# Turning the routed activation with VectorE block transposes in a mixture-of-experts tail

## The chip, the cores and the metric

One Trainium2 chip; the kernel runs on one of its cores. The time is device microseconds (us) of one launch. Everything is float32.

## The reference, cut to what matters

The kernel computes one transformer-like layer on 4 x 256 tokens with 256 channels: a bidirectional decayed scan, a gated linear recurrence, a second bidirectional scan, and then a feed-forward part with 2 shared experts and 8 routed ones, of which each token takes two. The change touches the routed experts alone:

```
scores = sigmoid(x @ w_router.T)                 # 1024 tokens, 8 experts
topk_w, topk_i = top_k(scores, 2); topk_w /= sum(topk_w)
gate = silu(x @ wg[e].T)                         # 256 -> 640
up   = x @ wu[e].T                               # 256 -> 640
out += topk_w * ((gate * up) @ wd[e].T)          # 640 -> 256
```

## The kernel before, in words

Up to about 176 us the kernel runs the scans, the shared experts and the router. The router gives each (token, choice) pair a slot; the slots are sorted by expert and padded so that a tile of 128 slots belongs to one expert. POOL scatters the token rows to their slots in memory (L423). There are always 23 tiles (`NTILES`), and the rest of the kernel is a loop over them, software-pipelined over five engines that meet at semaphores. All weights lie in SBUF by then.

For tile t the work is:

- SP loads the tile's 128 rows of 260 numbers (L355) into one of two buffers. It waits until tile t-2 has been transposed (`s_xt_done`) and its weights column has been formed (`s_w_done`).
- TensorE turns the rows, two 128 x 128 transposes (`slot_x`, L1103); ScalarE copies them to SBUF (L607).
- TensorE forms gate and up, 128 x 1280 (`gate_up`, L1114, 12 matmul instructions: three column blocks by two halves of the contraction, each recorded as two). Gate is ready after the second column block.
- ScalarE applies Silu to the gate (L613); VectorE multiplies it with up into `GA`, 128 x 640 (L940).
- TensorE turns `GA`, five 128 x 128 transposes into PSUM (`act_t`, L1123), and ScalarE copies the 128 x 640 result into `GAT` (L617).
- TensorE multiplies with the down weights (`down`, L1130, ten matmul instructions of 256 columns).
- VectorE weights the result (L947) and casts the token indices (L948, which raises `s_y_done`); POOL adds the rows to the output by an indirect DMA (L432), one at a time: each waits until the one before has landed (`s_acc`).

Each engine has its own fixed order. TensorE's in iteration t is `slot_x(t+1)`, `act_t(t-1)`, `gate_up(t)`, `down(t-1)`. So the transposes of `GA` and their copy lie behind the multiply of the tile before and ahead of a long `gate_up`. VectorE's order is `weights(t)` (L929, L931, L933: three one-column operations), `gate_up(t)` (L940), `weighted(t-1)` (L947, L948). ScalarE's is `act_t(t-1)` (the copy), `slot_x(t+1)` (the copy), `silu(t)`. The steady part is written as loops of two tiles on each engine. After the last `gate_up`, TensorE runs `down(21)`, `act_t(22)` and `down(22)`.

TensorE's warm-up matmuls (L1037, L1080) stand ahead of stages in which it has waited, in the early part.

Of the kernel before, what the change touches and what calls it, by code (L numbers as in the profile page):

```python
# [19 lines left out]
ALU = mybir.AluOpType  # L20
# [6 lines left out]
P = 128  # L27
B, T, C = 4, 256, 256
TD = 64
E, NSH, I = 8, 2, 640  # L30
# [4 lines left out]
IC = I // P  # L35
GU = 2 * I
WCOLS = CC * GU + IC * C
DOWN = CC * GU
NTILES = 2 * TT + E - 1
NPAD = NTILES + 1  # L40
SEG = T + 1
W1 = CC * SEG + 1
BEFORE_PROJECT = 6
BEFORE_BETA = 8
# [7 lines left out]
def build(nc, ctx, xT, fT_d, params, winT, wgateT, wrT, wall, slots, out):  # L52
    def sem(name):
        return ctx.enter_context(nc.semaphore(name))
# [113 lines left out]
    s_xt_done = sem("xt_done")  # L168
# [2 lines left out]
    s_up_done = sem("up_done")  # L171
    s_sg_done = sem("sg_done")
    s_ga_done = sem("ga_done")
    s_at_done = sem("at_done")
    s_att_done = sem("att_done")
    s_dn_done = sem("dn_done")
    s_y_done = sem("y_done")
# [1 line left out]
    s_w_done = sem("w_done")  # L179
    s_acc = sem("acc")  # L180
    s_tokc = sem("tokc")
    s_turn = sem("turn")

    def sb(name, shape, dt=F32):
        return ctx.enter_context(nc.sbuf_tensor("sb_" + name, shape, dt))
# [75 lines left out]
    def carve(region, at, n):  # L261
        a = at[0]
        at[0] += n
        return region[:, a:a + n]
# [19 lines left out]
    dead = WE[:, E, :]  # L284
    SG = carve(dead, used2, I)
    GA = carve(dead, used2, I)
    GAT = carve(dead, used2, I)
    YB = carve(dead, used2, 2 * C).rearrange("p (b n) -> p b n", b=2)

    def data(w1):  # L290
# [20 lines left out]
    def _(sp):  # L311
# [35 lines left out]
            sp.dma_start(XS[:, t, :], tiles[:, t, :]).then_inc(xs[t], 16)  # L347
        sp.wait_ge(s_base, B)
        sp.dma_start(out_v[:, B - 1, :, :], BASE[:, :, :]).then_inc(s_out_stored, 16)
        with sp.Fori(1, NPAD // 2) as h:  # L350
            for p in range(2):
                t = sp.snap(2 * h + p)
                sp.wait_ge(s_xt_done, t - 1)
                sp.wait_ge(s_w_done, t - 1)
                sp.dma_start(XS[:, p:p + 1, :], tiles[:, bass.ds(t, 1), :]).then_inc(xs[p], 16)  # L355

    @block.gpsimd
    def _(pool):
# [67 lines left out]
        def accumulate(t, p, first=False):  # L426
            pool.wait_ge(s_y_done, t + 1)
            if not first:
                pool.wait_ge(s_acc, 16 * t)
            pool.sem_inc(s_turn, 1)  # L430
            pool.wait_ge(s_out_stored, 16 * (B + 1))
            g.indirect_dma_start(out, bass.IndirectOffsetOnAxis(TI[:, p:p + 1], axis=0), YB[:, p, :],  # L432
                                 None, compute_op=ALU.add).then_inc(s_acc, 16)

        accumulate(0, 0, first=True)
        with pool.Fori(0, NTILES // 2) as h:
            for k in range(2):
                accumulate(2 * h + (1 + k), (1 + k) % 2)
        pool.wait_ge(s_acc, 16 * NTILES)

    def tokens(tile, n):
# [11 lines left out]
    def _(act):  # L453
# [148 lines left out]

        def slot_x(t, p):
            act.wait_ge(s_xt_done, t + 1)
            act.wait_ge(s_at_done, t - 1)
# [3 lines left out]
        def silu(t, p, first):  # L609
            act.wait_ge(s_gate_done, t + 1)  # L610
            if not first:
# [11 lines left out]
        silu(0, 0, True)  # L623
        with act.Fori(0, NTILES // 2) as h:
            for k in range(2):
                t = act.snap(2 * h + (1 + k))
                p = (1 + k) % 2
                act_t(t - 1)
                slot_x(t + 1, 1 - p)
                silu(t, p, False)  # L630
        act_t(NTILES - 1)

    @block.vector
    def _(dve):
# [287 lines left out]

        xs = (s_xs_a, s_xs_b)

        def weights(t, p, loads):

            dve.wait_ge(xs[p], loads)
            c1 = (slice(t, t + 1) if isinstance(t, int) else bass.ds(t, 1))
            v.tensor_scalar(WM[:, c1], XS[:, p, C:C + 1], EJF[:, c1], XS[:, p, C + 2:C + 3], ALU.is_equal,  # L929
                            ALU.mult).then_inc(s_w0_done, 1)  # L930
            v.tensor_copy(TK[:, c1], XS[:, p, C + 3:C + 4])  # L931
            dve.wait_ge(s_w0_done, t + 1)
            v.tensor_tensor(WT[:, c1], WM[:, c1], XS[:, p, C + 1:C + 2], ALU.add).then_inc(s_w_done, 1)  # L933

        def gate_up(t, p, first):
            dve.wait_ge(s_sg_done, t + 1)
            dve.wait_ge(s_up_done, t + 1)
            if not first:
# [3 lines left out]
        def weighted(t, p, wait_acc):  # L942
            dve.wait_ge(s_dn_done, t + 1)
            if wait_acc:
                dve.wait_ge(s_acc, 16 * (t - 1))
            c1 = (slice(t, t + 1) if isinstance(t, int) else bass.ds(t, 1))
            v.tensor_scalar(YB[:, p, :], psGU[p][:, GU:GU + C], WT[:, c1], None, ALU.mult)  # L947
            v.tensor_copy(TI[:, p:p + 1], TK[:, c1]).then_inc(s_y_done, 1)  # L948

        weights(0, 0, 16)  # L950
        gate_up(0, 0, True)

        for t in (1, 2):
            weights(t, t % 2, 16 * (t // 2 + 1))
            gate_up(t, t % 2, False)
            weighted(t - 1, (t - 1) % 2, False)
        with dve.Fori(1, NTILES // 2) as h:
            for k in range(2):
                t = dve.snap(2 * h + (1 + k))
                p = (1 + k) % 2  # L960

                weights(t, p, (h + (1 + k)) * 16)
                gate_up(t, p, False)
                weighted(t - 1, 1 - p, True)
        weighted(NTILES - 1, (NTILES - 1) % 2, True)

    @block.tensor
    def _(pe):
# [124 lines left out]
        wflat = WE[:, :, :].rearrange("p e n -> p (e n)")  # L1093

        def expert(t):
            c1 = (slice(t, t + 1) if isinstance(t, int) else bass.ds(t, 1))
            return pe.value_load(EJI[0:1, c1], min_val=0, max_val=E - 1)

        def slot_x(t, p, loads):
            pe.wait_ge(xs[p], loads)  # L1100
# [5 lines left out]
        def gate_up(t, p, wait_y):  # L1106
            e = expert(t)
            pe.wait_ge(s_xst_done, t + 1)
            for b0 in range(0, GU, 512):
                if b0 == 1024 and wait_y:  # L1110
                    pe.wait_ge(s_y_done, t - 1)
                n = min(512, GU - b0)
                for hc in range(CC):
                    last = mm(psGU[p][:, b0:b0 + n], XST[:, p, hc, :], wflat[:, bass.ds(e * WCOLS + (hc * GU + b0), n)],  # L1114
                              start=(hc == 0), stop=(hc == CC - 1))
                if b0 == 512:
                    last.then_inc(s_gate_done, 1)
            last.then_inc(s_up_done, 1)

        def act_t(t):  # L1120
            pe.wait_ge(s_ga_done, t + 1)
            for ic in range(IC):
                last = nc.tensor.transpose(psA[:, ic * P:(ic + 1) * P], GA[:, ic * P:(ic + 1) * P], IDENT[:, :])  # L1123
            last.then_inc(s_at_done, 1)

        def down(t, p):
            e = expert(t)
            pe.wait_ge(s_att_done, t + 1)
            for ic in range(IC):
                last = mm(psGU[p][:, GU:GU + C], GAT[:, ic * P:(ic + 1) * P],  # L1130
                          wflat[:, bass.ds(e * WCOLS + (DOWN + ic * C), C)], start=(ic == 0), stop=(ic == IC - 1))
            last.then_inc(s_dn_done, 1)

        pe.wait_ge(s_act_done, B * NSH * IC)
        gate_up(0, 0, False)
        pe.wait_ge(s_base, B)
        pe.wait_ge(s_xst_done, 2)
        for t in (1, 2):
            slot_x(t + 1, (t + 1) % 2, 16 * ((t + 1) // 2 + 1))
            act_t(t - 1)  # L1140
            gate_up(t, t % 2, t == 2)
            down(t - 1, (t - 1) % 2)
        with pe.Fori(1, NTILES // 2) as h:
            for k in range(2):
                t = pe.snap(2 * h + (1 + k))
                p = (1 + k) % 2

                slot_x(t + 1, 1 - p, (h + 2) * 16)
                act_t(t - 1)
                gate_up(t, p, True)  # L1150
                down(t - 1, 1 - p)
        act_t(NTILES - 1)
        down(NTILES - 1, (NTILES - 1) % 2)


# [46 lines left out]
```

## Time and profile before

| | |
|---|---|
| median of 3 runs | 361.18 us (361.09 to 364.83) |
| the profiled execution | 361.75 us, of which the traced span is 360.0 us |
| granted TensorE clock, mean | 0.976 |
| PE busy | 311.9 us, 87% |
| PE weight loads busy | 235.5 us, 65% |
| DVE (VectorE) busy | 187.7 us, 52% |
| ACT (ScalarE) busy | 127.3 us, 35% |
| POOL busy | 69.7 us, 19% |

A busy share is taken over the whole span, over stages with different limits; the stage from 180 us on is the one that the change touches, so its own rows are what counts. In a row of the timeline the first number is the start, the second the duration, and the square bracket says how long the engine had been idle and what ended that. "x5" says that five instructions are merged in one row. A granted clock of 1.00 is 2.4 GHz and one of 0.50 is 1.2 GHz.

### The profile page before, as it was taken

The page shows a single profiled execution, that of the slowest core. Times are in us where ns is not written, and L with a number is a line of the kernel's source. Part 1 is how long each engine was busy: PE and PEld are TensorE (multiplying, and loading weights), DVE is VectorE, ACT ScalarE, POOL GpSimd, SP SyncE. Part 2 cuts the span into 40 slices and gives each one's busy share as a digit, 9 for nine tenths or more (in the row PEclk, how much of TensorE's full clock was granted, in tenths as well). Part 3 has the DMA queues.
Part 4 walks back from the last instruction along what each step waited for, and adds up shares of the span by engine and source line. Part 5 has one row for each costly group of instructions (what it writes and reads, how often), then busy time and mean ns, then how long its engine had stood idle before and what let it go on. Part 6 is the DMA issues. An engine that isn't in the chain of part 4 may idle for free.

```text
span 360.0 us, 4708 instructions
## 1 busy us (share of the span) xinstructions
PE 311.9 (87%) x1337; PEld 235.5 (65%) x1338; DVE 187.7 (52%) x428; ACT 127.3 (35%) x234; POOL 69.7 (19%) x82
## 2 busy tenths in 40 slices
PE   0363959998998898899989999999999999999980
PEld 0242848876877687788846676667766776677660
DVE  5989889888999899684011123212222222122220
ACT  6043735865676567112041212221222222222210
POOL 5815000000000000057401111311131113111221
PEclk9996998999999999999999999999999999999996
DMA  8999930000000002995311311231123112321121
GB/s 257 441 338 366 426 163 0 0 31 0 0 0 29 0 1 92 391 375 212 103 46 30 46 29 29 42 46 30 29 42 45 30 29 34 50 33 29 29 24 20
DMA packets 15356, 35.28 MB, mean 98 GB/s; under 512 B 1649, under 2 KB 13041, under 8 KB 14065
## 3 DMA queue, kind: packets, MB, share of 16 engines
q1 hardware_dynamic: 11120, 29.86, 23.2%
q0 software_dynamic: 4080, 5.15, 9.4%
q10 hardware_dynamic: 144, 0.14, 0.3%
q8 instruction: 5, 0.08, 0.1%
q14 instruction: 7, 0.05, 0.0%
HBM read 25.62 MB, written 9.52 MB: 98 GB/s over the span
## 4 chain that ended last, share of the span: by engine, by line
PE 49%; DVE 24%; issue 8%; POOL 8%; ACT 6%; DMA 3%; DVEq 0%; ACTq 0%; SPq 0%; POOLq 0%
PE ps L1114 28%; PE ps L1130 13%; POOL slots L423 4%; DVE sb_weights L685 4%; DVE sb_weights L688 4%; PE ps L1123 3%; PE ps L1018 2%; DVE sb_weights L697 2%; DVE sb_gate_times_tanh L761 1%; PE ps L1103 1%; DVE sb_weights L718 1%; DVE sb_weights L702 1%; ACT L491 1%; ACT sb_z_first L493 1%; ACT sb_z_first L491 1%
## 5 line engine op out<-in xcount | busy, mean ns | idle before, releaser
L1114 PE MATMUL ps<-sb_weights,sb_slot_x_t 128*128 x276 | 102.8, 522 | 0.8 <-ACT sb_slot_x_t L621 0.7
L1114 PEld LDWEIGHTS ps<-sb_weights,sb_slot_x_t 128*128 128x128 f32 x276 | 50.7, 190 | 46.3 <-issue 45.2
L1018 PE MATMUL ps<-sb_x_t,sb_weights 128*128 128x256 f32 x320 | 73.0, 387 | 7.5 <-DVE sb_shared_act L767 7.5
L1018 PEld LDWEIGHTS ps<-sb_x_t,sb_weights 128*128 128x128 f32 x320 | 61.4, 194 | 17.3 <-DVE sb_shared_act L767 9.1
L940 DVE TENSOR_TENSOR sb_weights<-sb_weights,ps 128x640 f32<-128x640 f32 x23 | 18.9, 821 | 91.9 <-PE ps L1114 91.9
L432 POOL DMA_INDIRECT out<-sb_weights,sb_slot_token_idx x23 | 35.8, 1555 | 142.0 <-DVE sb_slot_token_idx L948 139.1
L1130 PE MATMUL ps<-sb_weights 128*128 x230 | 53.5, 380 | 0.9 <-ACT sb_weights L617 0.9
L1130 PEld LDWEIGHTS ps<-sb_weights 128*128 128x128 f32 x230 | 43.7, 190 | 6.9 <-issue 1.1
L1029 PE MATMUL ps<-sb_weights,sb_shared_act 128*128 128x256 f32 x160 | 37.0, 384 | 4.2 <-DVE sb_shared_act L767 4.2
L423 POOL DMA_INDIRECT slots<-sb_x_rows,sb_slot_idx x16 | 15.6, 977 | 128.6 <-DVE sb_slot_idx L909 124.0
L617 ACT COPY sb_weights<-ps 128x640 f32<-128x640 f32 x23 | 15.9, 692 | 69.5 <-PE ps L1123 69.5
L1029 PEld LDWEIGHTS ps<-sb_weights,sb_shared_act 128*128 128x128 f32 x160 | 29.9, 190 | 10.3 <-DVE sb_shared_act L767 6.6
L613 ACT ACTIVATE sb_weights<-ps 128x640 f32<-128x640 f32 x23 | 16.2, 703 | 56.9 <-PE ps L1114 56.9
L1037 PE MATMUL ps<-sb_weights,sb_ident 128*128 128x256 f32 x28 | 9.8, 523 | 23.2 <-DVE sb_weights L708 15.1
L947 DVE TENSOR_SCALAR sb_weights<-ps,sb_slot_weight 128x256 f32<-128x256 f32 x23 | 11.1, 484 | 34.5 <-PE ps L1130 34.5
L543 ACT ACTIVATE sb_tanh_gate<-ps 128x256 f32<-128x256 f32 x40 | 14.4, 377 | 34.3 <-PE ps L1018 17.7
L1037 PEld LDWEIGHTS ps<-sb_weights,sb_ident 128*128 128x128 f32 x28 | 7.5, 277 | 24.7 <-issue 14.8
L761 DVE SCALAR_TENSOR_TENSOR sb_gate_times_tanh<-sb_tanh_gate,ps 128x256 f32<-128x256 f32 x40 | 16.5, 413 | 4.9 <-ACT sb_tanh_gate L543 4.9
L688 DVE TENSOR_TENSOR_SCAN sb_weights<-sb_weights 128x515 f32<-128x515 f32 x16 | 18.8, 1216 | 0.4
L685 DVE TENSOR_TENSOR_SCAN sb_weights<-sb_weights 128x515 f32<-128x515 f32 x16 | 18.7, 1209 | 0.0
L767 DVE TENSOR_TENSOR sb_shared_act<-sb_gate_times_tanh,ps 128x256 f32<-128x256 f32 x40 | 16.8, 419 | 1.1
L1123 PE MATMUL ps<-sb_ident,sb_weights 128*128 128x128 f32 x115 | 16.4, 273 | 0.8 <-DVE sb_weights L940 0.8
(149 smaller groups left out, 292.7 us busy)
## 6 DMA issues: line engine op xcount, KB each, us to landing
sb_weights<-wall SPq DMA_DIRECT2D x10, 1920.0 KB, 14.0
slots<-sb_zero_row SPq DMA_DIRECT2D x1, 3120.0 KB, 26.1
sb_slot_rows<-slots SPq DMA_DIRECT2D x24, 130.0 KB, 2.1
out<-sb_base_rows SPq DMA_DIRECT2D x4, 256.0 KB, 2.1
sb_weights<-fT SPq DMA_DIRECT2D x1, 768.0 KB, 5.9
sb_weights<-xT SPq DMA_DIRECT2D x1, 768.0 KB, 7.3
out<-sb_weights,sb_slot_token_idx POOLq DMA_INDIRECT x23, 3.8
sb_weights<-fT SPq DMA_DIRECT2D x1, 256.0 KB, 3.5
```

Source lines behind the costliest of these rows:

```text
L423: g.indirect_dma_start(slots, bass.IndirectOffsetOnAxis(SLI[:, j:j + 1], axis=0), XR[:, tt, :], None).then_inc(s_rows_done, 16)
L432: g.indirect_dma_start(out, bass.IndirectOffsetOnAxis(TI[:, p:p + 1], axis=0), YB[:, p, :], None, compute_op=ALU.add).then_inc(s_acc, 16)
L685: last = v.tensor_tensor_scan(SBK[:, k, ::-1], D[L][:, ::-1], EK[:, k, ::-1], 0.0, ALU.mult, ALU.add)
L688: last = v.tensor_tensor_scan(SF[:, k, :], D[L], EK[:, k, :], 0.0, ALU.mult, ALU.add)
L761: v.scalar_tensor_tensor(TGG[:, c % 2, :], TG[:, c % 2, :], 1.0, PS[:, c % 4, 0:T], ALU.add, ALU.mult).then_inc(s_tgg_done, 1)
L940: v.tensor_tensor(GA, SG, psGU[p][:, I:2 * I], ALU.mult).then_inc(s_ga_done, 1)
L1018: last = mm(PS[:, c % 4, g * T:(g + 1) * T], WE[:, E + j, a0:a0 + P], X2T[:, hc, :], start=(hc == 0), stop=(hc == CC - 1))
L1029: last = mm(psB[:, tt * C:(tt + 1) * C], ACTS[:, j, ic, tt * P:(tt + 1) * P], WE[:, E + j, a0:a0 + C], start=False, stop=(j + tt + ic == N ...
L1037: mm(PS[:, 0, 0:T], IDENT[:, :], XA[:, 0, 0:T], start=True, stop=True)
L1114: last = mm(psGU[p][:, b0:b0 + n], XST[:, p, hc, :], wflat[:, bass.ds(e * WCOLS + (hc * GU + b0), n)], start=(hc == 0), stop=(hc == CC - 1))
L1123: last = nc.tensor.transpose(psA[:, ic * P:(ic + 1) * P], GA[:, ic * P:(ic + 1) * P], IDENT[:, :])
L1130: last = mm(psGU[p][:, GU:GU + C], GAT[:, ic * P:(ic + 1) * P], wflat[:, bass.ds(e * WCOLS + (DOWN + ic * C), C)], start=(ic == 0), stop=( ...
```

## The change

`act_t` leaves TensorE and ScalarE. VectorE turns `GA` itself, from SBUF to SBUF, by sixteen transposes. Each reads one quarter of the partitions (32 slots), takes from each of the five 128-column blocks the same 32 columns (32 x 160 numbers), turns each 32 x 32 block, and writes the result into one quarter of the partitions of `GAT`. The source quarter stays for four instructions and the destination quarter moves from one to the next. `GAT` has two buffers; before, it had one. VectorE's order becomes `weights(t)`, `gate_up(t)`, eight transposes, `weighted(t-1)`, eight transposes. TensorE's becomes `slot_x(t+1)`, `gate_up(t)`, `down(t-1)`, and ScalarE's `slot_x(t+1)`, `silu(t)`. `down(t)` now waits for VectorE's last transpose. The loops over the tiles are written out on every engine, the semaphore `s_turn` (raised and never waited on) is gone, and the PSUM of the turned activation is free.

```diff
-    GAT = carve(dead, used2, I)
+    GAT = [carve(dead, used2, I) for _ in range(2)]
...
-    psA = flat[:, 6 * 512:6 * 512 + I]
-    psX = flat[:, 6 * 512 + I:6 * 512 + I + C]
+    psX = flat[:, 6 * 512:6 * 512 + C]
...
-        with sp.Fori(1, NPAD // 2) as h:
-            for p in range(2):
-                t = sp.snap(2 * h + p)
-                sp.wait_ge(s_xt_done, t - 1)
-                sp.wait_ge(s_w_done, t - 1)
-                sp.dma_start(XS[:, p:p + 1, :], tiles[:, bass.ds(t, 1), :]).then_inc(xs[p], 16)
+        for t in range(2, NTILES):
+            sp.wait_ge(s_xt_done, t - 1)
+            sp.wait_ge(s_w_done, t - 1)
+            sp.dma_start(XS[:, t % 2, :], tiles[:, t, :]).then_inc(xs[t % 2], 16)
...
-        def act_t(t):
-            act.wait_ge(s_at_done, t + 1)
-            a.copy(GAT, psA).then_inc(s_att_done, 1)
...
+        silu(0, 0)
+        for t in range(1, NTILES):
+            if t + 1 < NTILES:
+                slot_x(t + 1, (t + 1) % 2)
+            silu(t, t % 2)
...
-            if not first:
-                dve.wait_ge(s_at_done, t)
+            if t:
+                dve.wait_ge(s_att_done, t)
             v.tensor_tensor(GA, SG, psGU[p][:, I:2 * I], ALU.mult).then_inc(s_ga_done, 1)
 
+        def act_t(t, p, slot_quads):
+            dve.wait_ge(s_ga_done, t + 1)
+            if t >= 2:
+                dve.wait_ge(s_dn_done, t - 1)
+            for q in slot_quads:
+                for r in range(P // QUAD):
+                    src = GA[q * QUAD:(q + 1) * QUAD, :].rearrange("p (i r j) -> p i r j", r=P // QUAD, j=QUAD)
+                    dst = GAT[p][r * QUAD:(r + 1) * QUAD, :].rearrange("p (i q j) -> p i q j", q=P // QUAD, j=QUAD)
+                    last = v.transpose(dst[:, :, q, :], src[:, :, r, :])
+            if q == P // QUAD - 1:
+                last.then_inc(s_att_done, 1)
...
+        for t in range(NTILES):
+            weights(t, t % 2)
+            gate_up(t, t % 2)
+            act_t(t, t % 2, range(0, 2))
+            if t:
+                weighted(t - 1, (t - 1) % 2)
+            act_t(t, t % 2, range(2, 4))
+        weighted(NTILES - 1, (NTILES - 1) % 2)
...
-        def act_t(t):
-            pe.wait_ge(s_ga_done, t + 1)
-            for ic in range(IC):
-                last = nc.tensor.transpose(psA[:, ic * P:(ic + 1) * P], GA[:, ic * P:(ic + 1) * P], IDENT[:, :])
-            last.then_inc(s_at_done, 1)
...
+        for t in range(1, NTILES):
+            if t + 1 < NTILES:
+                slot_x(t + 1, (t + 1) % 2)
+            gate_up(t, t % 2)
             down(t - 1, (t - 1) % 2)
```

## Rows read from the trace of the kernel before

**Rows 1.** The page's 40 slices of the span: PE's busy tenths and its granted clock.

```profile
PE   0363959998998898899989999999999999999980
PEclk9996998999999999999999999999999999999996
```

**Rows 2.** Busy time by stretch, 220 to 240 us: PE, PEld, DVE, ACT, POOL, clock, DMA.

```profile
220.00:240.00 20.00, 20.00 (x84) 13.96 (x83) 5.39 (x18) 5.01 (x9) 3.31 (x3) 1.00 0.24 33
```

**Rows 3.** The chain that ended last, one tile: start us, us, what.

```profile
252.56 0.22 PE ps L1103 x2
252.78 0.55 PE ps L1123 x5
253.32 4.30 PE ps L1114 x12
257.62 2.16 PE ps L1130 x10
```

**Rows 4.** Timeline, one tile: VectorE's six instructions, and POOL's issue after them.

```profile
257.71 0.82 DVE L940 TENSOR_TENSOR sb_weights<-sb_weights,ps 128x640 f32<-128x640 f32 x1 [3.90 <-PE ps L1114]
259.91 0.48 DVE L947 TENSOR_SCALAR sb_weights<-ps,sb_slot_weight 128x256 f32<-128x256 f32 x1 [1.38 <-PE ps L1130]
260.31 0.14 DVE L948 CAST sb_slot_token_idx<-sb_slot_token 128x1 uint32 x1
260.62 0.28 DVE L929 TENSOR_SCALAR sb_slot_weight_tmp<-sb_slot_rows,sb_tile_expert 128x1 f32 x1 [0.16 <-issue]
260.81 0.14 DVE L931 COPY sb_slot_token<-sb_slot_rows 128x1 f32 x1
261.01 0.16 DVE L933 TENSOR_TENSOR sb_slot_weight<-sb_slot_weight_tmp,sb_slot_rows 128x1 f32 x1
...
261.35 1.55 POOL L432 DMA_INDIRECT out<-sb_weights,sb_slot_token_idx  x1 [5.57 <-DVE sb_slot_token_idx L948]
```

**Rows 5.** Timeline of VectorE: two dependent instructions, then two that do not wait.

```profile
153.41 0.22 DVE L888 TENSOR_TENSOR sb_compare<-sb_running_totals,sb_iota 128x64 f32<-128x64 f32 x1
153.66 0.22 DVE L891 TENSOR_REDUCE sb_tiles_of_expert<-sb_compare 128x8 f32<-128x64 f32 x1
...
157.21 0.42 DVE L767 TENSOR_TENSOR sb_shared_act<-sb_gate_times_tanh,ps 128x256 f32<-128x256 f32 x1
157.55 0.41 DVE L761 SCALAR_TENSOR_TENSOR sb_gate_times_tanh<-sb_tanh_gate,ps 128x256 f32<-128x256 f32 x1
```

**Rows 6.** Groups by form: count, busy us, mean ns of one; 192 and 64 elements a partition.

```profile
L911 DVE TENSOR_TENSOR sb_compare<-sb_iota_tiles,sb_tiles_up_to 128x192 f32<-128x192 f32 x1 | 0.4, 354 | 0.0
L864 DVE TENSOR_TENSOR sb_chosen<-sb_onehot 128x64 f32<-128x64 f32 x1 | 0.2, 224 | 0.0
```

**Rows 7.** SP's row load: one issue in the timeline, and its times from issue to landing.

```profile
261.39 0.33 SPq L355 DMA_DIRECT2D sb_slot_rows<-slots  x1
...
DMA to landing us min/median/max: 2.0/2.1/3.2
```

**Rows 8.** Timeline: VectorE's multiply of the first tile and of the second.

```profile
186.41 0.82 DVE L940 TENSOR_TENSOR sb_weights<-sb_weights,ps 128x640 f32<-128x640 f32 x1 [5.93 <-PE ps L1114]
...
192.72 0.82 DVE L940 TENSOR_TENSOR sb_weights<-sb_weights,ps 128x640 f32<-128x640 f32 x1 [5.10 <-PE ps L1114]
```

**Rows 9.** Timeline of the end: the last tile's multiply, copy, index cast, and the last issue.

```profile
344.37 0.82 DVE L940 TENSOR_TENSOR sb_weights<-sb_weights,ps 128x640 f32<-128x640 f32 x1 [3.90 <-PE ps L1114]
...
347.02 0.69 ACT L617 COPY sb_weights<-ps 128x640 f32<-128x640 f32 x1 [2.86 <-PE ps L1123]
...
350.72 0.14 DVE L948 CAST sb_slot_token_idx<-sb_slot_token 128x1 uint32<-128x1 f32 x1
...
352.54 1.55 POOL L432 DMA_INDIRECT out<-sb_weights,sb_slot_token_idx  x1 [2.98 <-DMA out<-sb_weights,sb_slot_token_idx]
```

**Rows 10.** Timeline of PE in an early stage, after it had waited.

```profile
53.04 3.57 PE L1018 MATMUL ps<-sb_x_t,sb_weights 128*128 128x256 f32 x8 [2.48 <-DVE sb_shared_act L767]
```

**Rows 11.** Busy time by stretch (columns of Rows 2), just behind that wait.

```profile
54.00:55.00 1.00, 1.00 (x4) 0.76 (x3) 1.00 (x2) 0.00 (x0) 0.00 (x0) 0.50 0.00 0
```

More of the change, by code:

```diff
@@ L41 @@
 SEG = T + 1
+QUAD = 32
 W1 = CC * SEG + 1
@@ L181, in build @@
     s_tokc = sem("tokc")
-    s_turn = sem("turn")
     def sb(name, shape, dt=F32):
@@ L424, in _ @@
                                      XR[:, tt, :], None).then_inc(s_rows_done, 16)
-        def accumulate(t, p, first=False):
+        for t in range(NTILES):
             pool.wait_ge(s_y_done, t + 1)
-            if not first:
+            if t:
                 pool.wait_ge(s_acc, 16 * t)
-            pool.sem_inc(s_turn, 1)
             pool.wait_ge(s_out_stored, 16 * (B + 1))
-            g.indirect_dma_start(out, bass.IndirectOffsetOnAxis(TI[:, p:p + 1], axis=0), YB[:, p, :],
+            g.indirect_dma_start(out, bass.IndirectOffsetOnAxis(TI[:, t % 2:t % 2 + 1], axis=0), YB[:, t % 2, :],
                                  None, compute_op=ALU.add).then_inc(s_acc, 16)
[L435 to L438, printed above, removed]
         pool.wait_ge(s_acc, 16 * NTILES)
@@ L604, in slot_x, with silu @@
             act.wait_ge(s_xt_done, t + 1)
-            act.wait_ge(s_at_done, t - 1)
             act.wait_ge(s_up_done, t - 1)
             a.copy(XST[:, p, :, :].rearrange("p c n -> p (c n)"), psX).then_inc(s_xst_done, 1)
-        def silu(t, p, first):
+        def silu(t, p):
             act.wait_ge(s_gate_done, t + 1)
-            if not first:
+            if t:
                 act.wait_ge(s_ga_done, t)
             a.activation(SG, psGU[p][:, 0:I], ACT.Silu).then_inc(s_sg_done, 1)
-        def act_t(t):
-            act.wait_ge(s_at_done, t + 1)
-            a.copy(GAT, psA).then_inc(s_att_done, 1)
         for t, ps in ((0, psI), (1, psR)):
@@ L622, in _ @@
         base_rows(B - 1, B)
[L623 to L631, printed above, removed]
+        silu(0, 0)
[3 more added lines that the diff above has]
+            silu(t, t % 2)
     @block.vector
@@ L923, in _, with weights @@
         xs = (s_xs_a, s_xs_b)
[L925 to L929, printed above, removed]
+        def weights(t, p):
+            dve.wait_ge(xs[p], 16 * (t // 2 + 1))
+            v.tensor_scalar(WM[:, t:t + 1], XS[:, p, C:C + 1], EJF[:, t:t + 1], XS[:, p, C + 2:C + 3], ALU.is_equal,
                             ALU.mult).then_inc(s_w0_done, 1)
-            v.tensor_copy(TK[:, c1], XS[:, p, C + 3:C + 4])
+            v.tensor_copy(TK[:, t:t + 1], XS[:, p, C + 3:C + 4])
@@ L932, in weights, with gate_up @@
             dve.wait_ge(s_w0_done, t + 1)
-            v.tensor_tensor(WT[:, c1], WM[:, c1], XS[:, p, C + 1:C + 2], ALU.add).then_inc(s_w_done, 1)
-        def gate_up(t, p, first):
+            v.tensor_tensor(WT[:, t:t + 1], WM[:, t:t + 1], XS[:, p, C + 1:C + 2], ALU.add).then_inc(s_w_done, 1)
+        def gate_up(t, p):
             dve.wait_ge(s_sg_done, t + 1)
             dve.wait_ge(s_up_done, t + 1)
-            if not first:
-                dve.wait_ge(s_at_done, t)
+            if t:
+                dve.wait_ge(s_att_done, t)
@@ L943, in weighted @@
+        def weighted(t, p):
             dve.wait_ge(s_dn_done, t + 1)
-            if wait_acc:
+            if t >= 2:
                 dve.wait_ge(s_acc, 16 * (t - 1))
[L946 to L965, printed above, removed]
+            v.tensor_scalar(YB[:, p, :], psGU[p][:, GU:GU + C], WT[:, t:t + 1], None, ALU.mult)
+            v.tensor_copy(TI[:, p:p + 1], TK[:, t:t + 1]).then_inc(s_y_done, 1)
@@ L967, in _ @@
+        for t in range(NTILES):
+            weights(t, t % 2)
+            gate_up(t, t % 2)
+            act_t(t, t % 2, range(0, 2))
+            if t:
+                weighted(t - 1, (t - 1) % 2)
+            act_t(t, t % 2, range(2, 4))
+        weighted(NTILES - 1, (NTILES - 1) % 2)
     @block.tensor
@@ L1095, in expert, with slot_x @@
         def expert(t):
[L1096 to L1100, printed above, removed]
+            return pe.value_load(EJI[0:1, t:t + 1], min_val=0, max_val=E - 1)
+        def slot_x(t, p):
+            pe.wait_ge(xs[p], 16 * (t // 2 + 1))
             pe.wait_ge(s_xst_done, t)
@@ L1104, in slot_x, with gate_up @@
             last.then_inc(s_xt_done, 1)
-        def gate_up(t, p, wait_y):
+        def gate_up(t, p):
             e = expert(t)
@@ L1109, in gate_up @@
             for b0 in range(0, GU, 512):
-                if b0 == 1024 and wait_y:
+                if b0 == 1024 and t >= 2:
                     pe.wait_ge(s_y_done, t - 1)
@@ L1129, in down @@
             for ic in range(IC):
-                last = mm(psGU[p][:, GU:GU + C], GAT[:, ic * P:(ic + 1) * P],
+                last = mm(psGU[p][:, GU:GU + C], GAT[p][:, ic * P:(ic + 1) * P],
                           wflat[:, bass.ds(e * WCOLS + (DOWN + ic * C), C)], start=(ic == 0), stop=(ic == IC - 1))
@@ L1134, in _ @@
         pe.wait_ge(s_act_done, B * NSH * IC)
-        gate_up(0, 0, False)
+        gate_up(0, 0)
         pe.wait_ge(s_base, B)
         pe.wait_ge(s_xst_done, 2)
[L1138 to L1141, printed above, removed]
+        for t in range(1, NTILES):
+            if t + 1 < NTILES:
+                slot_x(t + 1, (t + 1) % 2)
+            gate_up(t, t % 2)
             down(t - 1, (t - 1) % 2)
[L1143 to L1152, printed above, removed]
         down(NTILES - 1, (NTILES - 1) % 2)
```

2 lines of the change are left out of this document (removed).

## The prediction

> **What bounds the kernel now.** I read the slices of the page first: PE is at nine tenths in nearly every slice from the middle on, at full clock [rows 1]. The busy time by stretch then says whose stage this is: in 20 us of the tile loop PE is busy for 20.00, VectorE for 5.39 and ScalarE for 5.01 [rows 2]. The chain that ended last holds only PE there, and shows what one of the 23 tiles costs: 0.22 for the two row transposes, 0.55 for the five transposes that the change removes, 4.30 for gate and up, 2.16 for down. That is a period of 7.22 us [rows 3]. The timeline shows what VectorE does in such a period: six instructions, with waits for PE of 3.90 and 1.38 us [rows 4]. So PE is the bound, and VectorE has about five and a half microseconds free in each tile. The question is whether sixteen transposes fit into them.
>
> **What is removed.** PE loses 0.55 us a tile, so its own period becomes 7.22 - 0.55 = 6.67 [rows 3]. ScalarE loses the copy of 0.69 [rows 9]; it had idle time beside PE, so in the steady part this is worth nothing by itself. Writing out the loops removes register work that no wait in rows 3 or 4 shows; I cost it at nothing, as PE's chain has no hole that it could fill, and its fetches of code run beside work.
>
> **What is added: VectorE's period.** In the new order, from one multiply to the next: the multiply itself 0.82 and 0.04 until a dependent instruction may start; eight transposes; the weighting, 0.40 to the start of the index cast, and 0.17 for that; eight transposes; and `weights`, 0.19 + 0.20 to its third instruction and 0.08 until the next may start. The 0.40, 0.19 and 0.20 are differences of starts in [rows 4], the 0.04 is the gap between dependent instructions [rows 5], 0.17 is the cast's 0.14 plus such a gap, and the 0.08 is what 0.34 leaves above 256 elements at 1.02 ns (below). The sum is 0.86 + 0.57 + 0.47 = 1.90, plus 16 times T, where T is the time from one transpose to the next.
>
> **T decides, and no row shows a transpose.** Each handles 160 elements a partition. Durations rise from 0.224 us at 64 elements to 0.354 at 192 [rows 6], 1.02 ns each, so 160 elements would take 0.321. A 32 x 32 block can't leave before its 32 columns are in, which as an upper bound makes it the 192-element row, 0.354. I take the middle, 0.338. The second question is whether neighbours overlap. Two independent instructions of 256 elements start 0.34 apart though each lasts 0.41 or 0.42, while a dependent one starts 0.03 after the end of the one before [rows 5]. With overlap T is 0.34 less 96 elements at 1.02 ns, 0.24. Without it, T is 0.321 at least and 0.354 + 0.04 = 0.394 at most. Every overlapping pair in the trace reads and writes the same 128 partitions. Each of these transposes writes another quarter than the one before it, so I take them as not overlapping, with a gap of 0.02, half of the dependent pair's largest: T = 0.358.
>
> The Trainium skill, VectorE: DVE Perf Modes, "Two Vector instructions with no wait between them", says that an instruction whose output begins in another group of 32 partitions than the last one's starts only when all earlier ones have finished; by its rule T is the duration, and by the overlap of rows 5 alone it would be 0.24, which makes the two results below differ by some 24 us. No row of before has such a pair. The same page, "The three transpose paths", gives 311 ns for 128 columns of bfloat16; an estimate from that, with 32 more columns at 1.02 ns, is 0.344 us, and the sum would end 2.2 us higher than mine.
>
> **The steady part.** VectorE's period is 1.90 + 16 x 0.358 = 7.63 us. This is above PE's 6.67, so the bound moves to VectorE, and the tile gets 0.41 us longer instead of 0.55 shorter. There are 21 periods from the multiply of tile 1 to that of tile 22 (192.72 to 344.37 before, [rows 8, 9], 7.22 each): 21 x 0.41 = 8.6 us.
>
> **The start.** The first multiply stays at 186.41 [rows 8]. Its transposes begin 0.86 later, take 5.73, and with `weights` (0.47) the second multiply comes at 193.47. It was at 192.72, so this adds 0.75. The bound from both sides: PE, which had `act_t(0)` to do there, now idles some 2.3 us until the first turned tile, and could lose clock, below.
>
> **The tail.** For the last tile the sixteen transposes lie open, where five PE transposes and a copy did. Before, the copy ended at 347.71, the index cast at 350.86, 3.15 later. POOL's issue came at 352.54, 8.17 after the last multiply's start; it was late by the landing of the tile before [rows 9]. Now the turned tile is ready 0.86 + 0.57 + 5.73 = 7.16 after the multiply's start, the cast is done 3.15 later, and POOL issues 0.90 after that (260.45 to 261.35, [rows 4]): 11.21. The landing of the tile before is no longer what is waited for. That adds 3.0 us. PE stands idle some 5.6 us before this last down product. In an early stage it idled for 2.48 us, and then eight matmuls took 3.57 us at a granted clock of 0.50, the lower of its two levels [rows 10, 11]. So I let the last down product run at that level, 4.3 instead of 2.16: 2.2 us more, between nothing and that.
>
> **The row loads.** SP's load waits for `weights` of two tiles before, which now stands behind sixteen transposes. It is issued 0.22 after (261.17 to 261.39, [rows 4, 7]) and lands 2.1 later, 3.2 at the worst. PE then needs 0.22 + 4.30 + 0.09 until VectorE may multiply [rows 3, 4]: together 6.9 from the end of `weights`, against 7.63 that VectorE takes. It is hidden, by 0.7 us; all landings at 3.2 would cost 0.4 a tile, some 8 us. The index cast of the tile before comes about 4.3 after the multiply, so POOL's adds keep a rhythm of one in 7.6 us and find the one before landed. ScalarE's Silu and copy fit beside.
>
> **The sum.** 8.6 + 0.75 + 3.0 + 2.2 = 14.5 us on the profiled execution's 361.75, 376.3. That execution was 0.57 above the median of the three runs, so against the median of 361.18 it is 375.7. In general the sum is 368 x T - 119.4, plus the clock: no change at T = 0.318 with the clock's 2.2.
>
> **Rivals.**
> *They overlap, and PE stays the bound (faster).* For it speaks the pair of rows 5; against it that these write a new quarter each time. T = 0.24 gives VectorE 5.74, under 6.67. Then 21 periods give -11.5, the start -1.1, the tail +1.1 and perhaps 2.2 of clock: 350 to 352 us. It decides at T under 0.30, where VectorE's period falls below PE's. Chance 0.14.
> *Four-byte elements go at half the rate (far slower).* 160 elements more at 1.02 ns make T 0.52 and the time 435. Only the copy-like rows speak on that, and they go at 1.02 ns. Chance 0.04.
> *The saving does not appear.* PE might have needed the 0.55 for its own waits and loads ahead of `gate_up`, or the row load might land late each time, with T low: about 361. Chance 0.04.
> My forecast, no overlap, has 0.78.
>
> **Range and chances.** Within the forecast T of 0.321 and 0.394 give 362 and 389; clock loss at the start (up to 2 us) and late rows widen that to 360 to 392. This is the likeliest case's own range and nearly 8 in 10 of all, so it stands. One per cent, 3.6 us, is what I take as told apart from no change. Faster: the overlapping case, 0.14. Within 1%: the third rival and the low end of mine, 0.08. Slower: 0.78.
>
> **What would show it.** Right: VectorE near 95% busy in the stage and PE's chain broken by waits for VectorE's last transpose ahead of L1130; the same transposes spaced by about 0.36 with starts behind ends; multiplies 7.6 apart; the last POOL issue about 11 after the last multiply; a granted clock of 0.50 in the last down product. Wrong: transposes starting 0.24 apart, PE busy without a hole, and tiles 6.67 apart; or PE waiting for the row load at the two row transposes. A duration far from 0.338 moves the time by 3.7 us for each 0.01.

## The result, and the profile after

The changed kernel takes 380.23 us in the median of four runs (374.32 to 384.45), the kernel before 361.47; the medians are 5.2% apart. The ratio of 1.040, with a 95% interval of 1.025 to 1.055, compares the means of the fast executions alone, those within 1.5% of the quickest (374.32 and 378.89 here, all four of before). Repeated, it gave 379.09 (374.58 to 384.14) against 361.57, ratio 1.041 (1.035 to 1.047). It is slower, as forecast, and inside the range of 360 to 392; the forecast of 375.7 was 4.5 us too low. The profiled execution took 374.32, of which 372.6 are the span, so it is the quickest of these runs, and what the others add must be found as well. Most kernels here, the one before too (361.2 or 364.4), have some executions that are about 3 us longer. In the two profiled ones of this kind, `b_early` and `c_looped_early` below, the first multiply stands at 189.4 and 189.9 instead of 185.8 to 186.6, so these 3 us lie in front of the change; they are left out below.

The page of the profiled execution, its slices and the largest group:

```profile
PE   0364969898989898999979999999999999999941
DVE  5989889898989896951099999999999999999950
PEclk9995999999999999999999999999999999999975
...
L929 DVE STREAM_TRANSPOSE sb_weights<-sb_weights 32x160 f32<-32x160 f32 x368 | 123.6, 336 | 5.9
```

VectorE, mostly at two tenths of a slice before, is now at nine in the whole tile stage, and 368 transposes of 336 ns fill it. The granted clock in the last two slices is 0.7 and 0.5. The timeline of one tile (answering to [rows 4]):

```profile
246.45 0.82 DVE L919 TENSOR_TENSOR sb_weights<-sb_weights,ps 128x640 f32<-128x640 f32 x1
247.31 2.78 DVE L929 STREAM_TRANSPOSE sb_weights<-sb_weights 32x160 f32<-32x160 f32 x8
250.10 0.48 DVE L937 TENSOR_SCALAR sb_weights<-ps,sb_slot_weight 128x256 f32<-128x256 f32 x1
250.50 0.14 DVE L938 CAST sb_slot_token_idx<-sb_slot_token 128x1 uint32<-128x1 f32 x1
250.68 2.79 DVE L929 STREAM_TRANSPOSE sb_weights<-sb_weights 32x160 f32<-32x160 f32 x8
253.50 0.27 DVE L908 TENSOR_SCALAR sb_slot_weight_tmp<-sb_slot_rows,sb_tile_expert 128x1 f32<-128x1 f32 x1
...
254.03 0.82 DVE L919 TENSOR_TENSOR sb_weights<-sb_weights,ps 128x640 f32<-128x640 f32 x1
```

No row but the last has room in front of it. Eight transposes last 2.78, so one follows the other after 0.349 us: the duration of 0.336 and a gap of 0.01. The tile is 7.58 us, from multiply to multiply; in 15 of the 21 it is 7.46 to 7.60, and the average over the 21 is (352.69 - 193.26) / 21 = 7.59, where it was 7.22.

TensorE in the same tile now starts with a wait:

```profile
248.64 0.44 PE L1084 MATMUL ps<-sb_ident,sb_slot_rows 128*128 128x128 f32 x2
249.11 0.37 ACT L596 COPY sb_slot_x_t<-ps 128x256 f32<-128x256 f32 x1 [2.88 <-PE ps L1084]
249.37 0.30 PEld L1095 LDWEIGHTS ps<-sb_weights,sb_slot_x_t 128*128 128x128 f32 x2 [0.53 <-issue]
249.38 4.56 PE L1095 MATMUL ps<-sb_weights,sb_slot_x_t 128*128 x12 [0.30 <-issue]
```

The waits by total, over the tile stage, say for what (us in total, times, the longest):

```profile
PEld ps L1084 <- DMA sb_slot_rows<-slots: 10.2, 20, 1.0
```

Twenty of the 21 row transposes waited for the row load. After such a wait gate and up start 0.74 us behind the row transposes instead of 0.22 [rows 3]; the profile puts 0.30 and 0.53 of idle time there down to "issue", that is, to nothing that it shows. Their first weight load stands 0.01 ahead of their first product, where it stands 0.21 ahead in the last tile (346.92 and 347.13), which has no row transposes in front of its gate and up. The end of the timeline:

```profile
352.69 0.82 DVE L919 TENSOR_TENSOR sb_weights<-sb_weights,ps 128x640 f32<-128x640 f32 x1
...
359.86 4.63 PE L1105 MATMUL ps<-sb_weights 128*128 x10 [5.04 <-DVE sb_weights L929]
364.53 0.48 DVE L937 TENSOR_SCALAR sb_weights<-ps,sb_slot_weight 128x256 f32<-128x256 f32 x1 [4.82 <-PE ps L1105]
...
365.35 1.55 POOL L427 DMA_INDIRECT out<-sb_weights,sb_slot_token_idx  x1 [6.64 <-DVE sb_slot_token_idx L938]
```

and the clock there (columns of [rows 2]):

```profile
360.00:361.00 1.00, 1.00 (x3) 0.82 (x4) 0.00 (x0) 0.00 (x0) 0.00 (x0) 0.50 0.35 52
```

The last down product had waited 5.04 us and ran at 1.2 GHz: 4.63 instead of 2.42. The last issue of POOL stands 12.66 behind the last multiply; it was 8.17 [rows 9]. The 12.6 us between the spans are the start, +0.5 (second multiply at 193.26, before 192.72), the 21 tiles, +7.8, the tail, +4.5, and -0.2 behind POOL's last issue.

### The profile page after: what moved, and what is told of

It is laid out like the page before. It is cut to its first block, busy times and chain, and to the rows that moved or that the text cites. A ratio compares the mean times of both kernels' runs of the same rounds, so it can differ in the third digit from the quotient of the medians.

```text
span 372.6 us, 4429 instructions
## 1 busy us (share of the span) xinstructions
PE 311.1 (84%) x1220; PEld 222.1 (60%) x1220; DVE 311.6 (84%) x796; ACT 113.0 (30%) x210; POOL 69.7 (19%) x82
## 4 chain that ended last, share of the span: by engine, by line
DVE 52%; PE 14%; issue 13%; POOL 7%; DMA 7%; ACT 5%; DVEq 0%; ACTq 0%; SPq 0%; POOLq 0%
DVE sb_weights L929 19%; PE ps L1095 11%; DMA sb_slot_rows<-slots 5%; DVE sb_weights L666 4%; DVE sb_weights L669 4%; POOL slots L419 4%; DVE sb_weights L919 3%; DVE sb_weights L678 2%; DVE sb_weights L937 2%; DVE sb_gate_times_tanh L742 2%; DVE sb_weights L683 1%; PE ps L1105 1%; DVE sb_weights L699 1%; ACT L481 1%; ACT sb_z_first L483 1%
## 5 line engine op out<-in xcount | busy, mean ns | idle before, releaser
L929 DVE STREAM_TRANSPOSE sb_weights<-sb_weights 32x160 f32<-32x160 f32 x368 | 123.6, 336 | 5.9
L1095 PE MATMUL ps<-sb_weights,sb_slot_x_t 128*128 x276 | 104.7, 529 | 7.3 <-issue 6.1
L1000 PE MATMUL ps<-sb_x_t,sb_weights 128*128 128x256 f32 x320 | 71.5, 380 | 6.8 <-DVE sb_shared_act L748 6.8
L1000 PEld LDWEIGHTS ps<-sb_x_t,sb_weights 128*128 128x128 f32 x320 | 60.2, 190 | 16.2 <-DVE sb_shared_act L748 8.4
L1105 PE MATMUL ps<-sb_weights 128*128 x230 | 56.2, 393 | 8.0 <-DVE sb_weights L929 8.0
L1019 PE MATMUL ps<-sb_weights,sb_ident 128*128 128x256 f32 x28 | 11.6, 601 | 23.2 <-DVE sb_weights L689 15.1
L596 ACT COPY sb_slot_x_t<-ps 128x256 f32<-128x256 f32 x21 | 7.8, 372 | 60.6 <-PE ps L1084 60.6
L1019 PEld LDWEIGHTS ps<-sb_weights,sb_ident 128*128 128x128 f32 x28 | 8.7, 321 | 25.6 <-issue 15.1
## 6 DMA issues: line engine op xcount, KB each, us to landing
sb_weights<-wall SPq DMA_DIRECT2D x10, 1920.0 KB, 14.5
```

The lines of the kernel that those rows point to most:

```text
L929: last = v.transpose(dst[:, :, q, :], src[:, :, r, :])
L1000: last = mm(PS[:, c % 4, g * T:(g + 1) * T], WE[:, E + j, a0:a0 + P], X2T[:, hc, :], start=(hc == 0), stop=(hc == CC - 1))
L1019: mm(PS[:, 0, 0:T], IDENT[:, :], XA[:, 0, 0:T], start=True, stop=True)
L1105: last = mm(psGU[p][:, GU:GU + C], GAT[p][:, ic * P:(ic + 1) * P], wflat[:, bass.ds(e * WCOLS + (DOWN + ic * C), C)], start=(ic == 0), sto ...
```

## The experiments

Theory: a transpose can't start before the one ahead of it has finished, since it changes quarter; this makes VectorE the bound at 7.46 us a tile, and the end costs 4.5 with 2.2 of it the clock. Rivals: the written-out loops, late rows, or the clock inside the loop. What spreads the runs from 374 to 384 was open at first. In the diffs, lines of the changed kernel are the minus side unless said otherwise, and all are cut to the lines that matter.

**The same kernel again** (`a_again`), for a second profile.

> The changed kernel once more. VectorE bound, 7.59 us a tile, in every execution: if that were all, every run would lie within 1 us of the profiled 374.3. Its other three runs were at 378.9 to 384.5. Theory: TensorE's short holes (about 1.0 us in 7.6) and the one of 2.2 us behind the second gate and up product let its clock fall in some executions; then medians of 377 to 382 with lower mean granted clocks in the longer ones, each 0.01 of clock going with 3 to 7 us. Rival: the spread has nothing to do with the clock and the clocks are equal within 0.002.

374.6, 374.9, 378.9, 379.3, 379.5 and 384.1 us; mean clocks 0.946 to 0.967, lower in the longest run, but not in step: 374.9 had 0.963 and 378.9 had 0.967. The profiled execution took 379.54, and shows what the quicker one doesn't. Three tiles took 10.71, 9.44 and 8.75 us. The first, in the timeline:

```profile
231.06 7.99 SPq L351 DMA_DIRECT2D sb_slot_rows<-slots  x2
...
234.77 0.44 PE L1084 MATMUL ps<-sb_ident,sb_slot_rows 128*128 128x128 f32 x2 [1.56 <-DMA sb_slot_rows<-slots]
...
235.51 6.26 PE L1095 MATMUL ps<-sb_weights,sb_slot_x_t 128*128 x12 [0.30 <-issue]
...
241.86 0.82 DVE L919 TENSOR_TENSOR sb_weights<-sb_weights,ps 128x640 f32<-128x640 f32 x1 [3.21 <-PE ps L1095]
```

The row load issued at 231.06 came 3.7 us later, the wait let the clock fall to 0.50 for some 3 us, gate and up took 6.26 instead of 4.56, and VectorE stood for 3.21 us. The DMA view of 231 to 235 us of this run says what was beside it (queue, kind: packets, MB, share of 16 engines; then issues with us to landing):

```profile
q8 instruction: 1, 0.02, 2.0%
q14 instruction: 1, 0.01, 0.5%
...
sb_slot_rows<-slots SPq DMA_DIRECT2D x1, 130.0 KB, 3.7
```

There is a fetch of code on queue 8, and a smaller one on queue 14. The two other long tiles have the first alone: landings of 3.5 and 3.3 us next to a fetch on queue 8. The quicker execution has these fetches too, about every 28 us, but none met a row load: no landing over 2.6.

**Idle products in the two large holes** (`a_warm`).

```diff
             gate_up(t, t % 2)
+            if t == 1:
+                stay_warm(10)
             down(t - 1, (t - 1) % 2)
+        stay_warm(24)
         down(NTILES - 1, (NTILES - 1) % 2)
```

> The changed kernel with ten idle 128-column products on TensorE ahead of the first down product (2.1 us, in its hole of 2.2) and 24 ahead of the last one (5.1 us, in its hole of 5.0); they write a bank of PSUM that nobody reads. Theory that the low clock sits at these two holes: the last down product takes 2.3 instead of 4.6 us, 2.3 us less in every run, 372 us, and if the other runs of the changed kernel lost their time at these two places, they come down to 372 as well, with a spread under 2 us. Rival: the spread comes from the holes of every tile, or from something else than the clock; then a spread of several us stays, with a lowest run near 372.

376.12 us, against 379.09 for the changed kernel on the same chip; the lowest runs differ by 1.9 (372.66, 374.58). The last down product after the idle ones:

```profile
360.54 2.32 PE L1149 MATMUL ps<-sb_weights 128*128 x10
```

It takes 2.32 instead of 4.63 and starts 0.16 later behind the last multiply. So the clock at the end was worth some 2.2 us, and 24 products that compute nothing give it back. The spread stayed (372.7 to 380.3): it does not come from these two holes. At the first hole, 2.18 us, the changed kernel had not lost the clock (1.00), so the ten products bought nothing.

**The loops alone** (`a_unroll`): the kernel before, with its loops written out and two buffers.

```diff
-        with pe.Fori(1, NTILES // 2) as h:
-            for k in range(2):
+        for t in range(1, NTILES):
```

> The kernel before with only the loops over the tiles written out on all five engines and two buffers for the turned activation; the five TensorE transposes and the ScalarE copy stay. Theory that this part is worth nothing: 361.2 us, ratio within 0.5% of 1, TensorE's tile at 7.22 us. Rival: the fetching of four times as much code, or the missing register work, is part of the 12.6 us; then 363 to 370 or 358 to 360.

360.34 against 361.57, ratio 0.997 (0.993 to 1.000): no loss, and 1.2 us less in the median. Its tiles are 7.22 as before. Two of its row loads landed after 4.0 and 3.3 us beside a fetch, and no tile became longer: the load is issued early there, and TensorE has it long before it needs it.

**Transposes that keep their quarter** (`a_samequarter`). Each writes the quarter that it reads; the routed result is another.

```diff
-                    dst = GAT[p][r * QUAD:(r + 1) * QUAD, :]...
-                    last = v.transpose(dst[:, :, q, :], src[:, :, r, :])
+                    dst = GAT[p][q * QUAD:(q + 1) * QUAD, :]...
+                    last = v.transpose(dst[:, :, r, :], src[:, :, r, :])
```

> The changed kernel, but every transpose writes the quarter of the partitions that it reads, so quarter and destination change only with every fourth one (the routed result is another one). Theory that a change of quarter is what keeps neighbours from overlapping: within each four they start about 0.24 us apart, each fourth step stays at 0.35, sixteen take 4.3 us, VectorE's period falls to 6.3, TensorE is the bound again at 6.7 to 6.9 a tile, 352 to 358 us. Rival, transposes never overlap: 0.35 apart throughout, and the time stays at 374 to 380.

358.83 us, ratio 0.989 (0.984 to 0.994). Same instruction, size and count, and the timeline has

```profile
250.94 2.04 DVE L957 STREAM_TRANSPOSE sb_weights<-sb_weights 32x160 f32<-32x160 f32 x8
```

2.04 us for eight, where the changed kernel has 2.78. VectorE waits for TensorE again, and the best tiles are about 6.68. Three tiles of 8.2 to 8.4 go with row loads that landed after 3.7, 3.5 and 3.0 us beside a code fetch; every second of the others is about 7.1, which I did not follow up. So the time is 0.8 above the top of what was expected. A step that stays in its quarter costs 0.23 to 0.27 us, 0.24 in the mean; the one in the middle of the eight, which changes quarter, costs 0.306 and starts 0.01 behind the end of the one before, whose duration is 0.29. This shows that the change of quarter, not the transpose, is what costs the other 0.1; two times 0.74 is more than the whole change of 0.24 (7.46 - 7.22) in the tile.

**Which quarter** (`b_swap`): the written one stays, the read one moves.

```diff
-            for q in slot_quads:
-                for r in range(P // QUAD):
+            for r in slot_quads:
+                for q in range(P // QUAD):
```

> The changed kernel with the sixteen transposes in another order: the written quarter stays for four instructions and the read quarter changes with each (before, the other way round). Theory that a change of either keeps neighbours apart: 0.349 us from one to the next as before, 374 to 384. Rival, only the written quarter matters: three in four steps fall to 0.245 us, sixteen take 4.3, TensorE is the bound at 6.7 a tile, and the time is 352 to 360.

379.26 us, ratio 1.045 (1.039 to 1.051), and eight transposes take 2.77:

```profile
251.07 2.77 DVE L929 STREAM_TRANSPOSE sb_weights<-sb_weights 32x160 f32<-32x160 f32 x8
```

No change: here, too, each starts 0.35 behind the one before, so either kind of move holds the next instruction. This execution has three long tiles again (10.88, 9.26 and 8.63), with row loads that landed after 3.9, 3.5 and 3.1 us beside a fetch on queue 8.

**The weight operations moved up** (`b_early`), code still fetched.

```diff
             act_t(t, t % 2, range(0, 2))
             if t:
                 weighted(t - 1, (t - 1) % 2)
+            if t + 1 < NTILES:
+                weights(t + 1, (t + 1) % 2)
             act_t(t, t % 2, range(2, 4))
```

> The changed kernel with one edit of order: VectorE's three small operations for the next tile's weights run between the two groups of eight transposes instead of behind them, so the row load is issued about 3 us earlier in each tile. Code is still fetched. Theory, row loads have too little slack: TensorE no longer waits for rows, a landing of 3.7 us costs nothing, the spread falls under 1.5 us, and VectorE's period stays at 7.6: 372 to 375. Rival, the late landings are only a sign of something else: median 379 and a spread of 5 us or more as before.

373.87 us, ratio 1.033 (1.028 to 1.038); beside two runs with the later start (377.6, 377.8), all lie from 372.9 to 374.2. TensorE never waits for rows; landings of 3.5 and 2.8 us beside fetches cost nothing; the tiles are 7.52 one after the other, but for the second (8.37) and one of 7.87, which stayed open. The second goes with the clock:

```profile
196.49 3.71 PE L1151 MATMUL ps<-sb_weights 128*128 x10 [2.68 <-DVE sb_weights L957]
```

TensorE had idled for 2.68 us ahead of the first down product, the granted clock was 0.50 from about 197.5 to 200.9 us, and that product took 3.71 instead of 2.42. The edit takes the spread away and 5.2 us of the median (379.1 to 373.9, on two chips, the kernel before at 361.57 and 361.95); of the lowest run it takes 1.7 (374.58 to 372.86). The expectation's 7.6 was the tile with waits in it.

**The changed kernel in loops** (`b_looped`), no code fetched in the steady part.

```diff
+        with dve.Fori(1, NTILES // 2) as h:
+            for k in range(2):
+                ...
+                act_t(t, p, range(0, 2), True)
+                weighted(t - 1, 1 - p, True)
+                act_t(t, p, range(2, 4), True)
```

> The changed kernel with its loops over the tiles kept as in the kernel before (bodies of two tiles on each engine), so that no code is fetched in the tile stage. In the profile of the changed kernel that took 377.8 us three of the row loads landed after 3.3 to 3.7 us instead of 2.1, each beside a fetch of code, and TensorE, VectorE and once the clock lost time behind each. Theory, late row loads beside code fetches make the spread of 374 to 384: here every load lands in 2.0 to 2.6 us, all runs lie within 1.5 us of each other, at 372 to 375. Rival, the spread is the clock's or the chip's own: a spread of 5 us or more stays without fetches.

380.05 us. Four of the runs lie from 379.55 to 380.09, two at 382.8 and 383.0. So the spread has shrunk, but the level is not the 372 to 375 that was expected. One fetch is left, where the loops are entered, and in the profiled execution it meets a row load:

```profile
sb_slot_rows<-slots SPq DMA_DIRECT2D x1, 130.0 KB, 3.9
```

TensorE waits 1.95 us, the clock falls, and that tile takes 11.25 (3.7 more than the shorter of the others). This execution is the one of 382.8, and it does not start late (first multiply at 186.58); whether the four near 380 lost less at the fetch is not shown. The other tiles are 7.60 and 7.95 in turn, with

```profile
259.47 0.82 DVE L932 TENSOR_TENSOR sb_weights<-sb_weights,ps 128x640 f32<-128x640 f32 x1 [0.35 <-PE ps L1123]
```

in each second one.

**Both** (`c_looped_early`).

> The changed kernel in loops and with the weight operations between the two groups of transposes. The looped version had tiles of 7.60 and 7.95 us in turn and lost 3.7 us at its one code fetch, where a row load landed after 3.9 us. Theory, the two are separate: with rows early that loss goes, TensorE never waits for rows, the tiles stay at about 7.6 and 7.9 (a loop's branch lies on VectorE's path), and the time is 376 to 377. Rival, the 7.95 was itself a late row: then 7.5 throughout, 373 to 374.

375.13 us, beside one late start (379.3) 374.3 to 375.4, and tiles of 7.51 and 7.62 in turn. The expectation was wrong on the tile: most of the 7.95 was the row load again, and the loop's own share is 0.1 in two tiles. The loss at the fetch is gone, but here that is no test of a late landing: the fetch, at 207.6, fell between two row loads (202.1 and 210.5) and met none. TensorE no longer waits for rows. The largest tile left is 8.39, the second one, again behind a down product that ran slower after 2.68 us of idling.

**Early rows and idle products** (`c_early_warm`).

> The two remedies at once on the changed kernel: weight operations between the groups, and idle products in TensorE's holes ahead of the first and the last down product. If the low clock of the last down product and the late rows are separate causes, the 5.2 us of the one (379.1 to 373.9) and the 2.2 us of the other add: 371 to 372 us, still about 10 us above the kernel before, all of it VectorE's period of 7.5 and the turning of the last tile on VectorE. Rival: no more than the early rows alone, 373.9.

372.35 us, ratio 1.029 (1.021 to 1.038), lowest 371.69. The 1.5 us below `b_early` are within the intervals of both. The traces say more: with its ten idle products the second tile takes 7.52 instead of 8.37, and the last down product takes 2.32 instead of 4.63 but starts 0.5 later, since the idle ones outlast the wait.

**Four blocks of five, a version meant to be faster** (`b_four_blocks`); VectorE turns four of the five column blocks, TensorE and ScalarE the fifth; k is 4, and 0 in the first and the last tile, which TensorE turns alone. ScalarE also takes over the weighting of the down product, and the weight operations are moved up. The minus line is the kernel before's.

```diff
-            a.copy(GAT, psA)...
+            a.copy(GAT[t % 2][:, k * P:I], psA[:, k * P:I])...
+            a.activation(YB[:, t % 2, :], psGU[t % 2][:, GU:GU + C], ACT.Copy, scale=WT[:, t:t + 1])
```

> A version meant to be faster than both, the result unchanged: VectorE turns four of the five column blocks (128 elements a transpose, about 0.317 us each), TensorE and ScalarE the fifth; the first and the last tile are turned by TensorE alone as in the kernel before; the weighting of the down product moves to ScalarE; the small weight operations stand between the two groups of transposes; loops written out. VectorE's period is 0.86 + 0.47 + 16 x 0.317 = 6.4, TensorE's 6.67 + 0.11 = 6.78, so TensorE is the bound: 21 x (7.22 - 6.78) = 9.2 us less than the kernel before, 350 to 354 us. Rival, ScalarE's extra operation or a wait for VectorE's transposes takes it back: 358 or more.

353.19 us, ratio 0.977 (0.973 to 0.982): faster than the kernel before, by 1.8 to 2.7%. TensorE is the bound, and its tiles are 6.79 and 6.91 in turn. Each second one loses 0.12 or so around its down product; what for stayed open. The timeline shows the shorter transposes and VectorE's slack:

```profile
247.61 0.82 DVE L953 TENSOR_TENSOR sb_weights<-sb_weights,ps 128x640 f32<-128x640 f32 x1 [0.52 <-PE ps L1124]
248.47 2.51 DVE L966 STREAM_TRANSPOSE sb_weights<-sb_weights 32x128 f32<-32x128 f32 x8
```

**Five blocks in that version** (`c_five_blocks`), one number changed.

> The faster version with one number changed: VectorE turns all five column blocks (160 elements a transpose) instead of four, except in the first and the last tile. By the sum VectorE's period is 0.86 + 0.47 + 16 x 0.349 = 6.91 and a little more, against TensorE's 6.67: VectorE bound at 6.95 to 7.0, against 6.85 measured with four blocks: 20 x 0.12 = 2.4 us more, 355 to 356 us. Rival, TensorE is still the bound, since it lost one more transpose of 0.11: 351 us.

359.38 us, ratio 0.994 (0.990 to 0.998), tiles of 7.14 throughout, VectorE bound. The 0.2 above the sum is a wait that the sum did not have:

```profile
257.05 0.82 DVE L953 TENSOR_TENSOR sb_weights<-sb_weights,ps 128x640 f32<-128x640 f32 x1 [0.20 <-DVE sb_weights L966]
```

With the small operations moved up, the next multiply follows the last transpose directly and waits for its semaphore, 0.2 us. The time is 3.4 above the top of what was expected, as 20 tiles of 7.14 instead of 6.95 to 7.0 give. Both versions carry all the other edits, so the fifth block alone costs some 6 us.

## Why the prediction was right, and where it was not

- **The bound moves to VectorE.** Right; `a_samequarter` and `b_four_blocks`, which relieve it, give TensorE back the bound.
- **T, no overlap.** 0.358 taken, 0.349 measured: the duration of 0.336 where 0.338 stood, the gap 0.01 where 0.02 stood. Worth 368 x 0.009 = 3.3 us. The Trainium skill, VectorE: DVE Perf Modes, "Two Vector instructions with no wait between them", has an instruction start only behind all earlier ones when its input or its output begins in another group of 32 partitions than the last one's. `a_samequarter` and `b_swap` agree: 0.24 us within a quarter, 0.35 when the written or the read one changes. The estimate of 0.344, from the 311 ns in the Trainium skill, VectorE: DVE Perf Modes, "The three transpose paths", stands beside 0.336.
- **The fixed part**, 1.90: 7.46 - 16 x 0.349 = 1.88 in tiles without a wait. (The gap of 0.04 that it takes from [rows 5] is 0.03 there.)
- **The start.** 0.75 forecast, and between the first two multiplies 0.94 more (7.25 for 6.31); the first came 0.4 earlier, so 0.5 counts. 0.32 of the 7.25 is a wait that the profile puts down to "issue" and that the forecast did not have. The clock did not fall after 2.18 us of idling; in `b_early` it fell after 2.68.
- **The tail.** 7.16 to the turned tile, measured 7.17, in part by luck: at T = 0.349 the sum is 7.01, and 0.16 passed from the end of the last transpose until TensorE started. From the last multiply to POOL's last issue 11.21 + 2.16 = 13.4 was forecast and 12.66 measured. The turned tile to the end of the cast took 5.21 for 3.15 + 2.16 = 5.31, and POOL issued 0.28 after the cast instead of 0.90. That lag belongs to the loops, which the prediction cost at nothing: it is 0.90 in the kernel before, `b_looped` and `c_looped_early`, and 0.28 in `a_unroll` and the changed kernel.
- **The row loads: the step that failed.** "It is hidden, by 0.7 us" is wrong. The sum 0.22 + 2.1 + 0.22 + 4.30 + 0.09 = 6.93 took TensorE's pieces from a stream without waits. In the tile shown above the small operations ended at 246.49, the load was issued 0.07 later and landed 2.08 after that, gate and up started 0.74 behind it where 0.22 stood, took 4.56 where 4.30 stood, and the multiply followed after 0.09: 7.54, and 7.58 from multiply to multiply. (Of that 0.26, 0.16 is the reading: the chain of [rows 3] counts a piece from the end of the one before, and the timeline has 4.46 for the same twelve products.) That is longer than VectorE's own 7.46, so there was no cover left at all, and the 21 tiles took 2.8 us more than 21 x 7.46.
- **"Its fetches of code run beside work"** failed too. They do, on the engines; but one that meets a row load delays its landing, here to 3.3 to 3.7 us instead of 2.1, and with the slack gone that costs 1.2 to 3.2 us a time, the larger with the clock. In the execution of 379.54 that is 5.5 us between first and last multiply over the one of 374.32. This, which the text had only as "3.2 at the worst" and as late rows each time, is what lifts the median, 5.9 us above the profiled execution and 4.5 above the forecast. `b_early` shows it by taking it away, while `a_unroll` shows that fetches and late landings alone do nothing.
- The terms of the profiled execution came to 12.6, forecast 14.5. The high T (3.3) and the late POOL issue (0.6) erred upwards by 3.9. Without them the forecast would have been 371.8, and the median 8.4 above it instead of 4.5: that the number came so close is in part luck.

## What to carry to other kernels

Count VectorE instructions that move between partition quarters at their whole duration (here 0.35 us from one to the next, where 0.24 was enough within a quarter), and look for the work that the new chain pushes back: here a small operation behind the transposes released a DMA, and moving it up gave 5 us of the median and took away the spread. A cover worked out from a stream that never waits has to be worked out again with the restart in it. Split a moved operation between both engines until their periods meet: four blocks of five gained 2.3%, five of five with the same other edits 0.6%. A version with these edits and no block on VectorE was not run; writing out the loops alone gave 0.3% (`a_unroll`).

## What was not expected of the hardware

- A code fetch of one packet (queue 8, 0.02 MB) can put the landing of a 130 KB row load from 2.1 up to 4.0 us. Over the thirteen profiled executions, seventeen row loads met one that began 0.5 to 1.3 us behind their issue, and landed after 2.8 to 4.0 us (twelve of them after more than 3.2); seven met one that began earlier or later, and landed after 2.0 to 2.6. It is not the only cause: one load landed after 3.4 beside POOL's add alone (`c_five_blocks`), and one after 3.5 beside a fetch on queue 14 alone (`b_four_blocks`). The fetches recur about every 22 to 34 us where loops are written out, and once at the entry of a loop; the one landing of 3.2 in [rows 7] stands beside such a one.
- TensorE lost its clock after a wait of 1.56 us inside a stream that was otherwise full (granted 0.50 from 236 us on in `a_again`), with a further 0.30 behind it, and after one of 2.68 (`b_early`), and in another execution kept it after 2.18 us. What decides is open.
- After a wait for rows TensorE idles 0.30 us more before its next group of products, and its weight load stands 0.01 ahead of them instead of 0.21. What takes the 0.30 is open.
- The multiply that waits for the semaphore of the transpose directly ahead of it starts 0.20 us behind its end in `c_five_blocks` and 0.13 in `b_early`, but 0.03 in ten tiles of `c_looped_early`, as the dependent instructions in [rows 5] do. What makes the difference is open.
